# Value projection of a cross-attention layer: two groups at once with the context rows stationary, against one group at a time with a transpose

## Chip, cores and metric

The kernel runs on one core of a Trainium2 chip. The metric is the device time of one execution in microseconds (us); the profile comes from one profiled execution of the same program. The engines are called TensorE (PE, with its weight loads PEld shown apart), VectorE (DVE), ScalarE (ACT), GpSimd (POOL) and SyncE (SP, which issues the DMAs).

## What is computed

The reference adds four layers to an input `x` of 4 batches, 512 rows and 512 columns: a first cross-attention, a ternary layer, a second cross-attention, and a gated MLP whose hidden values are thinned two out of four. The change is in the second cross-attention, which has 16 query heads and 8 key/value heads of 128:

```
q = layernorm(x) @ Wq          # 512 -> 16 heads x 128
k, v = ctx @ Wk, ctx @ Wv      # 256 -> 8 heads x 128, each used by two query heads
attn = softmax(q k^T / sqrt(128) + mask)
x = x + (attn @ v) @ Wo
```

All products are float32. The kernel splits each operand in two halves, a high part rounded to the engine's `fp32r` type and the rest, and computes a product as three matmuls (high x high, high x low, low x high), so one 128-deep step of a product is always three matmuls.

## The kernel before

The batches go in two pairs (`PAIRS`), b = 0 and 1 within a pair. For the second cross-attention the 8 key/value heads are 8 **groups**; a group has two query heads, h = 0 and 1. For each pair the first group is written out, groups 1 to 6 are the six passes of one loop whose body is `group_order(False)`, and the last group (`last_group_order`) is written out together with what comes after it. All five engines walk the same list of steps, each doing its own part of a step, so the order of that list is the order of work on every engine; nothing reorders it. Between engines there are only counting semaphores.

The steps that matter here, with the profile's lines: `K` and `Q` project keys and queries (PE line 636, copied out by ACT at 892, low half by DVE at 950 or 1027). `S` makes one 128-row tile of scores (PE 636), DVE adds the mask and takes the minimum (1043), ACT takes the exponential (843), and `RS` normalises it (DVE 1053, POOL 584). `T` transposes one 128-column strip of the normalised scores by four PE transposes (655) into one of two PSUM banks (the ring "t", banks 4 and 5); ACT writes the high half (861) and DVE the low half (950). `PV` multiplies a strip by the values (PE 762). `Y` is the output projection (PE 636, added to `x` by DVE at 1071). One call of `head` interleaves the T and PV of one head with the S of the head after it, and takes up to five lists of other steps, g0 to g4, to be placed between them. "Head (b, h)" below means such a call.

**The values before.** For each group and batch, step `VT` computes the values transposed: the 128 columns of `Wv` are stationary, the context's 512 rows stream past, 2 context chunks x 3 = 6 matmuls of 512 columns into a bank of the projection ring. DVE copies the bank to `v_tmp` (1031). Step `TV` then turns it with four PE transposes through the ring "t"; ACT and DVE write the two halves into `v_s`. A group has `VT` and `TV` of batch 1 in head (0, 0) and of batch 0, for the next group, in head (1, 1).

**The weights.** SP loads Wq, Wk and Wv of a group in one transfer and Wo in another, into a raw buffer. A split step makes the halves: ACT writes the high half (916), POOL subtracts it for the low half (595). `WK` and `WV` (256 columns each) stand at the end of head (0, 0); `WO` 0 and 1 at the end of head (0, 1); `WQ` 0 and 1 in g0 of head (1, 0), each of these four 512 columns wide. In ACT's part a pending exponential runs only after the next step that isn't a score, so a split can come ahead of it.

The normalised rows of the layer before, `xn`, are dead once they have been transposed at the start of the group loop, until the MLP.

Of the kernel before, what the change touches and what calls it, by code (L numbers as in the profile page):

```python
# [20 lines left out]
F32 = mybir.dt.float32  # L21
F32R = mybir.dt.float32r
# [6 lines left out]
P = 128  # L29
# [60 lines left out]
def first_layers_order(first):  # L90
# [7 lines left out]
    else:  # L98
# [13 lines left out]
def load_qkv():  # L112
    return [("WK",), ("WV",), ("WQ", 0), ("WQ", 1)]


def head(b, h, ahead, g0, g1, g2, g3, g4):

    t, v = [("T", b, h, j) for j in range(NT)], [("PV", b, h, j) for j in range(NT)]
# [5 lines left out]
def group_order(first):  # L124
# [4 lines left out]
    k, v, q0, q1 = load_qkv()  # L129
    k1, v1 = ([], []) if first else ([("K", 1)], [("VT", 1)])  # L130
# [7 lines left out]
def last_group_order():  # L138

    t, v, s = ([[tiles(op, b, h) for h in range(HPG)] for b in (0, 1)] for op in ("T", "PV", "S"))  # L140
# [7 lines left out]
        n[1][0][3], ("VT", 1), v[0][0][2], s[1][0][0], s[1][0][1], t[0][1][0], n[0][1][0], v[0][0][3],  # L148
        t[0][1][1], y[1][1], ("TV", 1), s[1][0][2], s[1][0][3], v[0][1][0], t[0][1][2], n[0][1][1], n[0][1][2],
# [11 lines left out]
def mlp_order(first, last, crossing=False):  # L161
# [95 lines left out]
PER_GROUP = total_moves(group_order(False))  # L257
PER_CHUNK = total_moves(mlp_order(False, False))
PIECES = 2 * 2 + 6 * CHUNKS
W_STEPS = 6 * GROUPS  # L260


def build(nc, x_in, xt_in, ctxt_in, mask_in, wqk0_in, bqk0_in, w0t_in, b0_in,
          wqkv_in, wo_in, wgu_in, wd_in, out):
# [4 lines left out]
    with ExitStack() as es:  # L269
# [21 lines left out]
        xn = sb("xn", [P, 2, NT, D])  # L291
        prob = sb("prob", [P, 2, NT, S])
        raw = sb("raw", [P, 3, 2 * D])
        v_tmp = sb("v_tmp", [P, S])
# [29 lines left out]
        wv, at = half_views(at, KC, DH)  # L324
        k_t, _ = half_views(at, 2, S, low=l0_end)
        assert at + 2 * S == att_at
# [3 lines left out]
        v_s, at = half_views(at + 2 * S, 2, NT, DH)  # L330
# [14 lines left out]
        raw_v = raw_flat[:, nq + nk:nq + 2 * nk].rearrange("p (k n) -> p k n", k=KC)  # L345
        raw_o = raw_flat[:, nq + 2 * nk:nq + 2 * nk + HPG * D].rearrange("p (h n) -> p h n", h=HPG)
        w0_raw, w0_flag = xn[:, 1], prob[:, 0]
        wqk0_raw = v_tmp[:, :].rearrange("p (m c n) -> p m c n", m=2, c=KC)
# [25 lines left out]
        qkv_landed, wo_landed = sem("qkv_landed"), sem("wo_landed")  # L374
# [7 lines left out]
        def run(eng, cnt, steps):  # L382


            for pair in range(PAIRS):
                steps(opening_order() if pair == 0 else crossing_order(), pair)
                steps(first_layers_order(pair == 0) + group_order(True), pair)
# [3 lines left out]
                cnt.after_loop(before, PER_GROUP, GROUPS - 2)  # L391
                steps(last_group_order() + mlp_order(True, False), pair)
# [41 lines left out]
        def _(sp):  # L434
# [21 lines left out]
            def load_qkv(g):  # L456
                sp.dma_start(raw_flat[:, 0:nq + 2 * nk], wqkv_in[bass.ds(g, 1)][0]).then_inc(qkv_landed, 16)

            def load_wo(g):
                sp.dma_start(raw_flat[:, nq + 2 * nk:nq + 2 * nk + HPG * D], wo_in[bass.ds(g, 1)][0]).then_inc(wo_landed, 16)  # L460
# [9 lines left out]
            for pair in range(PAIRS):  # L470
# [40 lines left out]
                load_qkv(0)  # L511
                sp.wait_ge(piece_split, base + 4)
                load_wo(0)
                with sp.Fori(1, GROUPS) as g:
                    split = sp.snap(g * 6 + w_base)
                    sp.wait_ge(w_split, split - 2)
                    stand(sp)
                    load_qkv(g)
                    sp.wait_ge(w_split, split + 2)
                    stand(sp)  # L520
                    load_wo(g)
# [88 lines left out]
        def _(pe):  # L610
# [47 lines left out]
            def steps(order, pair):  # L658
                for e in order:
# [79 lines left out]
                    elif op in ("K", "VT", "Q"):  # L739
                        b = e[1]  # L740
                        pe.wait_ge(w_split, cnt.value("w", made["W" + op[0]]))
# [6 lines left out]
                        else:  # L748
                            args = [(part(wk if op == "K" else wv, c), part(ctx_t, b, c)) for c in range(KC)]
                        products(proj_ps[at["pj"] % 2][:, :], args, xt_ready(b, op == "Q" and h == 0)).then_inc(full["pj"], 1)  # L750
                    elif op == "TV":
                        ready("pj", made["VT", e[1]])
                        claim("t", at["t"])
                        transpose4(at["t"], lambda i: v_tmp[:, i * P:(i + 1) * P])
                    elif op == "PV":
                        b, h, j = e[1:]
# [416 lines left out]
```

## Time and profile before

| | us |
|---|---|
| median of 3 runs (1627.06 to 1628.13) | 1627.92 |
| the profiled execution's own time | 1628.11 |
| its span in the trace | 1626.2 |
| PE busy in the span | 1587.2 |
| VectorE, ScalarE, GpSimd busy | 961.5, 768.7, 611.8 |
| one pass of the group loop | 57.83 |

The profiled execution agrees with the median to 0.2 us; 1.9 us of its time lie outside the span. A PE "busy" time here includes the tail of pipelined matmuls, so the distance from one start to the next, not the length of one instruction, is what an instruction costs in a row of its kind.

### The profile page before, as it was taken

How to read it: one execution, taken by the hardware profiler on the slowest of the kernel's cores; microseconds unless marked ns; L12 is line 12 of the kernel's file. 1: busy time of each engine (PE TensorE's matmuls, PEld its weight loads, DVE VectorE, ACT ScalarE, POOL GpSimd, SP SyncE). 2: the span in 40 equal slices, each digit the busy share in tenths (PEclk: the TensorE clock that was granted, in tenths of full speed). 3: DMA queues.
4: the chain of work that ended last, by engine and by line, in shares of the span. 5: the costliest groups of instructions: out<-in, count | busy, mean ns of one | idle time of the engine just before them, and what ended most of it. 6: DMA issues, size and time to landing. Idle time of an engine off the chain costs nothing.

```text
span 1626.2 us, 23627 instructions
## 1 busy us (share of the span) xinstructions
PE 1587.2 (98%) x7586; PEld 1302.1 (80%) x7586; DVE 961.5 (59%) x2041; ACT 768.7 (47%) x1488; POOL 611.8 (38%) x580
## 2 busy tenths in 40 slices
PE   6999999999999999999899999999999999999998
PEld 5878888888888788888777788888888887888886
DVE  6866566666666564445567666666656664634543
ACT  5565555555555532332346655555555554332321
POOL 4533332332332353453535423323332332742532
PEclk9999999999999999999999999999999999999999
DMA  4001100100100220210230001000000011211101
GB/s 178 30 17 33 33 26 6 32 32 0 32 13 20 72 78 1 77 64 13 68 136 21 32 2 33 32 0 32 32 11 21 13 40 52 78 34 44 64 1 52
DMA packets 18746, 63.41 MB, mean 39 GB/s; under 512 B 1920, under 2 KB 2432, under 8 KB 18560
## 3 DMA queue, kind: packets, MB, share of 16 engines
q1 hardware_dynamic: 18400, 61.35, 11.1%
q10 hardware_dynamic: 288, 1.31, 0.2%
q8 instruction: 34, 0.56, 0.2%
q14 instruction: 24, 0.20, 0.0%
HBM read 58.46 MB, written 4.19 MB: 39 GB/s over the span
## 4 chain that ended last, share of the span: by engine, by line
PE 87%; DVE 4%; ACT 4%; issue 2%; POOL 2%; DMA 0%; POOLq 0%; ACTq 0%; DVEq 0%
PE bank L636 57%; PE bank L762 10%; PE bank L799 10%; PE bank L655 8%; PE bank L731 1%; DVE area L950 1%; ACT xn L881 1%; ACT area L861 1%; ACT area L916 1%; ACT prob L843 1%; POOL x L572 1%; DVE prob L1043 1%; DVE xn L1100 1%; POOL prob L584 0%; POOL area L600 0%
## 5 line engine op out<-in xcount | busy, mean ns | idle before, releaser
L636 PE MATMUL bank<-xt,area 128*128 128x512 f32 x2304 | 538.2, 390 | 1.8 <-DVE prob L1078 1.4
L636 PE MATMUL bank<-area 128*128 128x512 f32 x1968 | 530.4, 405 | 2.4 <-DVE area L950 1.4
L636 PEld LDWEIGHTS bank<-xt,area 128*128 128x128 f32 x2304 | 431.6, 188 | 92.2 <-DVE prob L1078 2.2
L636 PEld LDWEIGHTS bank<-area 128*128 128x128 f32 x1968 | 347.7, 189 | 64.6 <-DVE area L950 2.3
L584 POOL TENSOR_SCALAR prob<-prob,srec,any_valid 128x512 f32<-128x512 f32 x256 | 195.5, 769 | 505.5 <-DVE srec L1053 504.2
L950 DVE TENSOR_TENSOR area<-bank,area 128x512 fp32r<-128x512 f32 x400 | 272.2, 689 | 182.9 <-ACT area L861 174.3
L595 POOL TENSOR_TENSOR area<-raw,area 128x512 fp32r<-128x512 f32 (+2 forms) x144 | 220.7, 1551 | 167.1 <-ACT area L916 166.8
L843 ACT ACTIVATE prob<-prob,smin 128x512 f32<-128x512 f32 x256 | 185.0, 723 | 194.1 <-DVE smin L1043 194.1
L762 PE MATMUL bank<-area 128*128 128x512 f32 x768 | 219.1, 394 | 3.1 <-DVE area L950 3.1
L861 ACT ACTIVATE area<-bank 128x512 fp32r<-128x512 f32 x304 | 177.2, 588 | 94.8 <-PE bank L655 94.8
L1078 DVE TENSOR_TENSOR prob<-bank,xn 128x512 f32<-128x512 f32 x64 | 44.2, 691 | 261.0 <-ACT xn L920 258.5
L600 POOL TENSOR_TENSOR area<-prob,area 128x512 fp32r<-128x512 f32 x64 | 109.3, 1736 | 227.7 <-ACT area L931 227.7
L799 PE MATMUL bank<-area 128*128 128x512 f32 x768 | 178.0, 390 | 1.1 <-POOL area L600 0.8
L1043 DVE CUSTOM_DVE_ANT_0 prob<-bank,mask_add 128x512 f32<-128x512 f32 x256 | 172.9, 677 | 2.6 <-PE bank L636 2.4
L655 PE MATMUL bank<-ident,prob 128*128 128x128 f32 x1088 | 163.6, 275 | 10.9 <-POOL prob L584 4.3
L762 PEld LDWEIGHTS bank<-area 128*128 128x128 f32 x768 | 142.2, 188 | 39.5 <-DVE area L950 10.5
L655 PEld LDWEIGHTS bank<-ident,prob 128*128 128x128 f32 x1088 | 134.7, 141 | 48.3 <-POOL prob L584 6.5
L799 PEld LDWEIGHTS bank<-area 128*128 128x128 f32 x768 | 144.0, 188 | 32.4 <-POOL area L600 2.1
L920 ACT ACTIVATE xn<-bank 128x512 f32<-128x512 f32 x64 | 38.1, 596 | 220.2 <-PE bank L636 220.2
L1071 DVE TENSOR_TENSOR x<-bank,x 128x512 f32<-128x512 f32 x192 | 128.2, 686 | 18.4 <-PE bank L799 13.4
L1027 DVE SCALAR_TENSOR_TENSOR area<-bank,area 128x512 fp32r<-128x512 f32 x64 | 44.3, 692 | 143.0 <-ACT area L892 143.0
L892 ACT ACTIVATE area<-bank 128x512 fp32r<-128x512 f32 x96 | 57.1, 595 | 131.1 <-PE bank L636 131.0
(79 smaller groups left out, 1117.1 us busy)
## 6 DMA issues: line engine op xcount, KB each, us to landing
raw<-in_L_ffn_w_gate_up SPq DMA_DIRECT2D x32, 512.0 KB, 3.3
raw<-in_L_xattn_Wqkv SPq DMA_DIRECT2D x16, 768.0 KB, 4.3
raw<-in_L_xattn_Wo SPq DMA_DIRECT2D x16, 512.0 KB, 3.3
raw<-in_L_ffn_w_down SPq DMA_DIRECT2D x16, 512.0 KB, 3.4
raw<-in_x_cols SPq DMA_DIRECT2D x8, 512.0 KB, 6.9
x<-in_x SPq DMA_DIRECT2D x4, 1024.0 KB, 8.4
out<-x SPq DMA_DIRECT2D x8, 512.0 KB, 2.8
raw<-in_ctx_cols SPq DMA_DIRECT2D x4, 512.0 KB, 3.7
```

What stands on the lines that cost most here:

```text
L584: pool.tensor_scalar(prob[:, u, i, :], prob[:, u, i, :], srec[:, u, i:i + 1], any_valid[:, b:b + 1], ALU.mult, ALU.mult).then_inc(norm_don ...
L595: pool.tensor_tensor(dst[1], src, dst[0].bitcast(F32), ALU.subtract)\
L600: pool.tensor_tensor(h_t[1][:, e[1], r], h_f[:, r, :], h_t[0][:, e[1], r].bitcast(F32), ALU.subtract).then_inc(h_split, 1)
L636: last = nc.tensor.matmul(dst, w, m, start=(k, i) == (0, 0), stop=(k, i) == (len(pairs) - 1, 2))
L655: last = nc.tensor.transpose(tr_ps[n % 2][:, i * P:(i + 1) * P], src(i), ident[:, :])
L762: last = nc.tensor.matmul(o_ps[:, :], w, m, start=(j, k) == (0, 0), stop=(j, k) == (NT - 1, 2))
L799: last = nc.tensor.matmul(bank[RINGS["yf"][at["yf"] % 4]][:, :], w, v, start=(k, m) == (0, 0), stop=(k, m) == (NR - 1, 2))
L843: nc.scalar.activation(prob[:, u, i, :], prob[:, u, i, :], ACT.Exp, bias=smin[:, u, i:i + 1], scale=-1.0, accum_out=ssum[:, u, i:i + 1]).t ...
L861: nc.scalar.activation(dst[0], src, ACT.Copy).then_inc(hi_done, 1)
L950: V.tensor_tensor(dst[1], src, dst[0].bitcast(F32), ALU.subtract).then_inc(bump, amount)
L1043: V.tensor_tensor_reduce(out=prob[:, u, i, :], in0=score_ps[at["s"] % 2][:, :], in1=mask_add[:, b, :], scale=1.0, scalar=MIN_START, op0=AL ...
L1071: V.tensor_tensor(x[:, b, i, :], src, x[:, b, i, :], ALU.add).then_inc(taken[ring], 1)
```

## The change

The values of **two** groups are made at once and already in the layout that `PV` wants. Step `V` (b, k) takes 128 context rows as stationary operand and streams the 256 columns of two groups' `Wv` past: for each of two row tiles 2 chunks x 3 = 6 matmuls of 256 columns, 12 per step, into the two halves of one bank of the ring "t". ACT and DVE write the two halves of the result straight into `v_all`, which lies where `xn` lay. `VT`, `TV` and the DVE copy are gone. The loop body is now an even and an odd group, run twice per pair, and groups 0, 1, 6 and 7 are written out. Batch 1 gets its two `V` steps in head (0, 0) of an even group (for a pair's first group the first of them stands ahead of it), batch 0 in head (1, 1) of an odd group (at the start, in the first layers); the other heads of these kinds have nothing in their place. `WV` is split once per two groups, 512 columns wide; `WO` moves from the end of head (0, 1) to g0 of head (1, 0), ahead of `WQ`. SP's loads follow: queries and keys per group, values per two groups, output weights per group.

On PE, in a written-out group's head (1, 1) of the first pair (`bank4`, `bank5` are the ring "t", `bank0`, `bank1` the projections, `bank2`, `bank3` scores, `bank6` PV, `bank7` Y), before:

```order
L636 MATMUL bank2<-area 128x512 x3
L636 MATMUL bank0<-area 128x512 x6
L762 MATMUL bank6<-area 128x512 x3
L655 MATMUL bank4<-ident,prob 128x128 x4
L636 MATMUL bank3<-area 128x512 x3
L636 MATMUL bank7<-area 128x512 x6
L762 MATMUL bank6<-area 128x512 x3
L636 MATMUL bank1<-xt,area 128x512 x12
L762 MATMUL bank6<-area 128x512 x3
L655 MATMUL bank5<-ident,v_tmp 128x128 x4
L636 MATMUL bank7<-area 128x512 x6
```

and now, in the odd group 1 (line numbers are those of the changed file, 653 for 636, 672 for 655, 785 for 762):

```order
L653 MATMUL bank2<-area 128x512 x3
L653 MATMUL bank4<-area 128x256 x12
L785 MATMUL bank6<-area,v_all 128x512 x3
L672 MATMUL bank5<-ident,prob 128x128 x4
L653 MATMUL bank3<-area 128x512 x3
L653 MATMUL bank7<-area 128x512 x6
L785 MATMUL bank6<-area,v_all 128x512 x3
L653 MATMUL bank0<-xt,area 128x512 x12
L785 MATMUL bank6<-area,v_all 128x512 x3
L653 MATMUL bank4<-area 128x256 x12
L653 MATMUL bank7<-area 128x512 x6
```

The six wide matmuls and, later, four transposes have become two rows of twelve narrow ones.

On ACT, from the end of head (0, 1) into head (1, 0) of the first group, before (916 is a split's high half, 861 a transposed strip's, 843 an exponential):

```order
L898 ACTIVATE area<-bank6 128x512
L916 ACTIVATE area<-raw 128x512 x2
L861 ACTIVATE area<-bank5 128x512
L861 ACTIVATE area<-bank4 128x512
L843 ACTIVATE prob,ssum<-prob,smin 128x512
L916 ACTIVATE area<-raw 128x512
L843 ACTIVATE prob,ssum<-prob,smin 128x512
L916 ACTIVATE area<-raw 128x512
L861 ACTIVATE area<-bank5 128x512
L892 ACTIVATE area<-bank0 128x512
```

and now (941, 884 and 866 are those lines):

```order
L921 ACTIVATE area<-bank6 128x512
L884 ACTIVATE area<-bank5 128x512
L884 ACTIVATE area<-bank4 128x512
L866 ACTIVATE prob,ssum<-prob,smin 128x512
L941 ACTIVATE area<-raw 128x512
L866 ACTIVATE prob,ssum<-prob,smin 128x512
L941 ACTIVATE area<-raw 128x512 x3
L884 ACTIVATE area<-bank5 128x512
L915 ACTIVATE area<-bank0 128x512
```

The two `WO` splits stood ahead of the head's first two strips; now they stand behind them, around the second exponential, and ahead of the `WQ` splits and the third strip.

```diff
...
-        ("Q", 0, 0), ("LN", 1), ("VT", 0), s[0][0][0], s[0][0][1], ("TV", 0), xt[1][0], n[0][0][0], s[0][0][2], xt[1][1],
-        n[0][0][1], s[0][0][3], xt[1][2], n[0][0][2], ("Q", 0, 1), n[0][0][3], xt[1][3], ("VT", 1),
+        ("Q", 0, 0), ("LN", 1), ("V", 0, 0), s[0][0][0], s[0][0][1], ("V", 0, 1), xt[1][0], n[0][0][0], s[0][0][2], xt[1][1],
+        n[0][0][1], s[0][0][3], xt[1][2], n[0][0][2], ("Q", 0, 1), n[0][0][3], xt[1][3], ("V", 1, 0),
...
-    o = head(0, 0, (0, 1), [], k1, v1, [("Q", 1, 0)], [("TV", 1), *yp[0], k, v])
-    o += head(0, 1, (1, 0), [], yp[1], yp[2], [("Q", 1, 1)], [*yp[3], ("WO", 0), ("WO", 1)])
-    o += head(1, 0, (1, 1), [q0, q1], [("K", 0)], [y[0][0]], [("Q", 0, 0)], [y[0][1]])
-    o += head(1, 1, (0, 0), [], [("VT", 0)], [y[0][2]], [("Q", 0, 1)], [("TV", 0), y[0][3]])
+    v1 = [[], []] if odd else [[] if first else [("V", 1, 0)], [("V", 1, 1)]]
+    v0, wv = ([[("V", 0, 0)], [("V", 0, 1)]], [("WV",)]) if odd else ([[], []], [])
+    o = head(0, 0, (0, 1, odd), [], k1, v1[0], [("Q", 1, 0)], [*v1[1], *yp[0], ("WK",), *wv])
+    o += head(0, 1, (1, 0, odd), [], yp[1], yp[2], [("Q", 1, 1)], yp[3])
+    o += head(1, 0, (1, 1, odd), [("WO", 0), ("WO", 1), ("WQ", 0), ("WQ", 1)], [("K", 0)], [y[0][0]], [("Q", 0, 0)], [y[0][1]])
+    o += head(1, 1, (0, 0, odd), [], v0[0], [y[0][2]], [("Q", 0, 1)], [*v0[1], y[0][3]])
...
-        n[1][0][3], ("VT", 1), v[0][0][2], s[1][0][0], s[1][0][1], t[0][1][0], n[0][1][0], v[0][0][3],
-        t[0][1][1], y[1][1], ("TV", 1), s[1][0][2], s[1][0][3], v[0][1][0], t[0][1][2], n[0][1][1], n[0][1][2],
+        n[1][0][3], v[0][0][2], s[1][0][0], s[1][0][1], t[0][1][0], n[0][1][0], v[0][0][3],
+        t[0][1][1], y[1][1], s[1][0][2], s[1][0][3], v[0][1][0], t[0][1][2], n[0][1][1], n[0][1][2],
...
-                with eng.Fori(1, GROUPS - 1) as g:
-                    before = cnt.loop(eng.snap(g - 1), PER_GROUP)
-                    steps(group_order(False), pair)
...
+                with eng.Fori(1, GROUPS // 2 - 1) as g:
+                    before = cnt.loop(eng.snap(g - 1), PER_TWO)
+                    steps(group_order(False, False) + group_order(False, True), pair)
...
-                    elif op == "TV":
-                        ready("pj", made["VT", e[1]])
+                    elif op == "V":
+                        b, k = e[1:]
+                        pe.wait_ge(w_split, cnt.value("w", made["WV"]))
                         claim("t", at["t"])
-                        transpose4(at["t"], lambda i: v_tmp[:, i * P:(i + 1) * P])
+                        for i in range(2):
+                            rows = slice((2 * k + i) * P, (2 * k + i + 1) * P)
+                            last = products(tr_ps[at["t"] % 2][:, 2 * i * DH:2 * (i + 1) * DH],
+                                            [(part(ctx_t, b, c, rows), part(wv, c)) for c in range(KC)])
+                        last.then_inc(full["t"], 1)
...
-                    elif op == "VT":
-                        dve.wait_ge(full["pj"], cnt.value("pj", at["pj"] + 1))
-                        V.tensor_copy(v_tmp[:, :], proj_ps[at["pj"] % 2][:, :]).then_inc(taken["pj"], 1)
...
```

## Rows read from the trace of the kernel before

**Rows 1.** The page: the span; busy time, share and instructions of each engine.

```profile
span 1626.2 us, 23627 instructions
...
PE 1587.2 (98%) x7586; PEld 1302.1 (80%) x7586; DVE 961.5 (59%) x2041; ACT 768.7 (47%) x1488; POOL 611.8 (38%) x580
```

**Rows 2.** Windows: one middle group of the loop; the header names the columns.

```profile
core 0: us, PE busy (x) PEld busy (x) DVE busy (x) ACT busy (x) POOL busy (x), PEclk, DMA share, GB/s
...
402.62:460.45 57.83, 57.65 (x290) 47.50 (x289) 35.88 (x87) 31.02 (x67) 18.69 (x23) 1.00 0.07 23
```

**Rows 3.** Chain of waits: start and length in us, what.

```profile
434.75 0.43 PE bank L655 x4
...
439.98 2.06 PE bank L636 x9
```

**Rows 4.** Timeline, PE: parts of head (1,0), then of head (1,1).

```profile
177.42 0.94 PE L636 MATMUL bank<-area 128*128 128x512 f32 x3
178.56 0.50 PE L762 MATMUL bank<-area 128*128 128x512 f32 x1 [0.19 <-DVE area L950]
...
185.77 2.88 PE L636 MATMUL bank<-xt,area 128*128 128x512 f32 x12
...
190.54 0.60 PE L655 MATMUL bank<-ident,prob 128*128 128x128 f32 x4
...
192.02 0.94 PE L636 MATMUL bank<-area 128*128 128x512 f32 x3
192.80 0.86 PE L762 MATMUL bank<-area 128*128 128x512 f32 x3
```

**Rows 5.** Waits of the whole run: total us, times, longest.

```profile
PE bank L762 <- DVE area L950: 3.1, 16, 0.3
```

**Rows 6.** Waits of PE, 80 to 120 us.

```profile
PE bank L655 <- POOL prob L584: 2.2, 3, 1.0
PE bank L655 <- DVE area L950: 0.6, 1, 0.6
```

**Rows 7.** Waits of PE, 518 to 560 us.

```profile
PE bank L636 <- DVE area L950: 0.7, 1, 0.7
PE bank L762 <- DVE area L950: 0.4, 2, 0.3
```

**Rows 8.** Lines by form: the transposes of TV, a plain weight load.

```profile
L799 PEld LDWEIGHTS bank<-area 128*128 128x128 f32 x768 | 144.0, 188 | 32.4 <-POOL area L600 2.1 <-DVE x L1071 0.7
...
L655 PE MATMUL bank<-ident,v_tmp 128*128 128x128 f32 x128 | 19.1, 272 | 0.0
```

**Rows 9.** Timeline, weight loads at the end of TV: start, length, what.

```profile
434.81 0.14 PEld L655 LDWEIGHTS bank<-ident,v_tmp 128*128 128x128 f32 x1
434.92 0.19 PEld L636 LDWEIGHTS bank<-area 128*128 128x128 f32 x1
...
435.02 0.42 PEld L636 LDWEIGHTS bank<-area 128*128 128x128 f32 x2
```

**Rows 10.** Timeline, ACT at head (1,0): the WO splits, the copies behind.

```profile
176.14 1.16 ACT L916 ACTIVATE area<-raw 128x512 fp32r<-128x512 f32 x2 [0.77 <-PE bank L636]
177.20 1.10 ACT L861 ACTIVATE area<-bank 128x512 fp32r<-128x512 f32 x2
```

**Rows 11.** Timeline: POOL's WQ splits; ACT's first exponential of head (1,1).

```profile
180.56 2.54 POOL L595 TENSOR_TENSOR area<-raw,area 128x512 fp32r<-128x512 f32 x2 [1.19 <-ACT area L916]
...
193.14 0.72 ACT L843 ACTIVATE prob<-prob,smin 128x512 f32<-128x512 f32 x1 [0.24 <-DVE smin L1043]
```

**Rows 12.** Chain of waits in the first layers: WV split, bias adds.

```profile
55.09 0.75 POOL area L595
55.84 4.03 POOL x L572 x4
```

**Rows 13.** DMA, 205 to 490 us: the queues; an issue, us to landing.

```profile
q1 hardware_dynamic: 1296, 5.77, 6.3%
...
raw<-in_L_xattn_Wo SPq DMA_DIRECT2D x5, 512.0 KB, 3.3
```

More of the change, by code:

```diff
@@ L289, in build @@
         rstd = sb("rstd", [P, 2, NT])
-        xn = sb("xn", [P, 2, NT, D])
+        with nc.sbuf_tensor("xn", [P, 2, NT, D], F32) as xn:
+            pass
+        v_all = sb("v_all", [P, 2, 2, NT * 2 * DH], F32R)
         prob = sb("prob", [P, 2, NT, S])
         raw = sb("raw", [P, 3, 2 * D])
-        v_tmp = sb("v_tmp", [P, S])
+        wqk0_raw = sb("wqk0_raw", [P, 2, KC, P])[:, :, :, :]
         xt = sb("xt", [P, 2, 2, KD, S], F32R)
@@ L329, in build @@
         assert at == l0_end
-        v_s, at = half_views(at + 2 * S, 2, NT, DH)
+        wv, at = half_views(at + 2 * S, KC, 2 * DH)
+        v_s = [v_all[:, :, k] for k in range(2)]
         wo, at = half_views(at, HPG, D)
@@ L510, in _ @@
                 sp.wait_ge(piece_split, base + 3)
-                load_qkv(0)
+                load_qk(0, 0)
+                load_v(0)
                 sp.wait_ge(piece_split, base + 4)
[L513 to L516, printed above, removed]
+                load_wo(0, 0)
+                with sp.Fori(0, GROUPS // 2 - 1) as two:
+                    split = sp.snap(two * W_TWO + w_base)
+                    sp.wait_ge(w_split, split + 4)
                     stand(sp)
-                    load_qkv(g)
-                    sp.wait_ge(w_split, split + 2)
+                    load_qk(two, 1)
+                    sp.wait_ge(w_split, split + 7)
                     stand(sp)
-                    load_wo(g)
+                    load_wo(two, 1)
+                    sp.wait_ge(w_split, split + 9)
+                    stand(sp)
+                    load_qk(two + 1, 0)
+                    load_v(two + 1)
+                    sp.wait_ge(w_split, split + 13)
+                    stand(sp)
+                    load_wo(two + 1, 0)
+                sp.wait_ge(w_split, w_base + 3 * W_TWO + 4)
+                load_qk(GROUPS // 2 - 1, 1)
+                sp.wait_ge(w_split, w_base + 3 * W_TWO + 7)
+                load_wo(GROUPS // 2 - 1, 1)
                 fw = base + 4
@@ L759, in steps @@
                         ready("t", made["t", j])
-                        ops = three(part(v_s, b, j), part(p_t, j % 2))
+                        cols = slice((2 * j + odd) * DH, (2 * j + odd + 1) * DH)
+                        ops = three(part(v_s, b, cols), part(p_t, j % 2))
                         for k, (w, m) in enumerate(ops):
@@ L811, in tile_halves @@
                 return part(att_t[e[1]], e[2]), src
[L812 to L813 removed]
+            if op == "V":
+                return part(v_s, e[1], slice(e[2] * S, (e[2] + 1) * S)), src
             return part(p_t, e[3] % 2), src
@@ L1149 @@
     gu = gu.reshape(2, KD, P, CHUNKS, P, NR).transpose(3, 5, 2, 0, 1, 4).reshape(CHUNKS, NR, P, 2 * KD * P)
-    qkv = [np.asarray(inputs[f"L1_xattn_W{m}"]) for m in "qkv"]
-    qkv = [w.reshape(-1, P, GROUPS, w.shape[1] // GROUPS).transpose(2, 1, 0, 3).reshape(GROUPS, P, -1) for w in qkv]
-    wo = np.asarray(inputs["L1_xattn_Wo"]).reshape(GROUPS, HPG, DH, D).transpose(0, 2, 1, 3).reshape(GROUPS, DH, HPG * D)
+    two = GROUPS // 2
+    q, k = (np.asarray(inputs[f"L1_xattn_W{m}"]) for m in "qk")
+    q, k = (w.reshape(-1, P, two, 2, w.shape[1] // GROUPS).transpose(2, 3, 1, 0, 4).reshape(two, 2, P, -1) for w in (q, k))
+    v = np.asarray(inputs["L1_xattn_Wv"]).reshape(-1, P, two, 2 * DH).transpose(2, 1, 0, 3).reshape(two, P, -1)
+    wo = np.asarray(inputs["L1_xattn_Wo"]).reshape(two, 2, HPG, DH, D).transpose(0, 1, 3, 2, 4).reshape(two, 2, DH, HPG * D)
     laid = {
```

75 lines of the change are left out of this document (38 added, 37 removed), and 6 rows, old and new, of the table MOVES.

## The prediction

> **What bounds the kernel now.** I read the page first. TensorE is busy for 98% of the span, VectorE for 59% [rows 1]. That alone does not prove a bound, so I looked at the windows of one pass of the group loop: 57.83 us, in which TensorE has 290 matmuls and is busy for 57.65, at a granted clock of 1.00, the 2.4 GHz level, while VectorE has 21.95 us idle, ScalarE 26.81 and GpSimd 39.14 [rows 2]. The chain of waits in that stretch is almost nothing but TensorE [rows 3]. So inside the loop the time is the number of matmuls times their pace, plus what few waits there are. Of those one repeats: the first PV of head (1, 0) waits for VectorE [rows 4, 5]. At the start of a pair's loop and at its end TensorE does wait, for some 3 us and 1 us [rows 6, 7]; there the other engines set the pace.
>
> **What is removed.** VT is 6 matmuls of 512 columns. In the chain 9 such matmuls take 2.06 us, 0.229 each [rows 3], so VT takes 1.37. TV's four transposes take 0.43 there (0.44 in most places), 0.109 each. Eight groups, two batches and two pairs make 32 of each, which the 128 transposes in the lines confirm [rows 8]: 32 x (1.37 + 0.44) = 58.0 us of TensorE. The 32 copies on VectorE lie beside TensorE's work and are worth nothing by themselves.
>
> **What is added.** There are 32 steps V (4 pairs of groups, 2 batches, 2 halves, 2 pairs of batches), each of 12 matmuls of 256 columns: 384 in all. They stream the same number of columns as the 192 that go. No row of before has a matmul of 256 columns, so its pace is bounded by the two widths that are there. From below, half of the 512's pace: 0.1145 us, hence V = 1.37 and 44.0 us in all. From above, in the main forecast, a straight line between 0.109 for 128 columns and 0.229 for 512: 0.109 + 128 x 0.120/384 = 0.149, hence 57.2 us. But the line takes the 0.109 of the transposes as caused by their columns, and the single weight loads speak against that. After the last transpose one load of an fp32r operand starts at 434.92 and the next at 435.02 [rows 9], as close as the transposes are, while the loads themselves are written as 0.14 and 0.19 long. So about 0.11 is what a 128-column weight load needs before the next can follow, whatever comes after it, and it is hidden under a matmul of that length or more. A matmul of 256 columns is then just about balanced with its load. I take 0.122, a little above the half and above the load's 0.11, for what two streams in close balance cost each other: V = 1.46, 46.8 us in all. Removed and added make -11.2 us, with bounds -14.0 and -0.8.
>
> **The wait that goes.** In head (1, 0) the three score matmuls at 177.42 are followed by PV at 178.56, 1.14 us later; in head (1, 1) the same pair stands 0.78 apart [rows 4]. The 0.36 are lost because ScalarE does the two WO splits at 176.14, until 177.30, and only then the strip's copy at 177.20 [rows 10], which VectorE and then PV need. With WO behind the first two strips ScalarE is free when the first strip's transposes end. Head (1, 1) has its second scores 1.48 after its first transpose (192.02 against 190.54) and four transposes take 0.60 [rows 4], so in head (1, 0) that is near 176.6 (177.42 - 1.48 + 0.60), 0.6 before 177.20, which is more than the 0.36. The wait stands in all six passes of both pairs (12 of the 16 of its row [rows 5]): 12 x 0.36 = -4.3 us; the other bound is nothing, if VectorE's output add, which stands ahead of it, holds the strip back instead.
>
> What pays for it is late in head (1, 0). The third strip's copy and GpSimd's work now come behind four splits. By head (1, 1), which has no splits, the first exponential starts 2.60 and ends 3.32 after the head's first transpose (193.14 against 190.54) [rows 4, 11]. Then ScalarE makes the first half of WO, 0.6, and GpSimd follows at 1.27 each [rows 11]: all four are done at about 9.0 after the head's start. The first who needs the last of them is Q at 185.77, 9.8 after the head's start, and 9.5 without the wait [rows 4]. So 0.4 to 0.5 us of cover remain where there were 2.7 (GpSimd's two WQ halves end at 183.10 [rows 11]). I cost the move at nothing beside the gain, by that cover.
>
> **Smaller terms.** In the first layers WV is 512 columns instead of 256. Its POOL part, 0.75 us, stands in the chain right ahead of the bias adds [rows 12]; at 1.27 [rows 11] that chain grows by 0.5 per pair, +1.1 with rounding up for ScalarE (bounds 0 and 1.5). At the start of a pair's loop the new order puts four V (5.8 us) where two VT and two TV stood (3.6). TensorE waits there for about 3 us [rows 6], so most of the added 2.2 is hidden; but ScalarE, whose exponentials are in that chain, has two more copies of 0.6 and loses a WV split of 0.4. I take 1.0 of 2.2 as paid: -1.2 per pair, -2.4 in all (bounds -3.2 and 0). In a pair's last group the reverse happens: VT and TV leave, 1.8 us, from a stretch that already waits for 1.1 [rows 7], so I take 0.7 of it as turning into wait: +1.4 in all (bounds 0 and 3.6). Heads that lose their V step lose cover, too: in an even head (1, 1) the next head's first transpose comes 1.8 us earlier than it does now; VectorE and GpSimd have the idle time for it [rows 2], and I charge nothing. Where instead V is in g2, an exponential stands behind V's copy on ScalarE, with over 6 us of matmuls until its row is needed.
>
> The transfers are no term. SP issues a few more, each a group ahead of its split, and the queues from 205 to 490 us are busy for 6.3% [rows 13].
>
> **The sum.** The profiled execution took 1628.1 (span 1626.2 and 1.9 outside), 0.2 above the median. 1628.1 - 58.0 + 46.8 - 4.3 + 1.1 - 1.0 = 1612.7; I say **1613**. With every term at its low end it is 1606.6; with the pace at 0.149, no gain at the start and the whole loss at the end, about 1627.
>
> **Rivals.**
>
> *The weight load sets the pace.* If a matmul can't follow faster than the 0.188 us which a plain weight load is shown to take [rows 8], V is 2.26 us and the 384 cost 72.2: 1628.1 - 58.0 + 72.2 - 4.3 + 1.1 - 1.0 = 1638, slower. It decides from a pace of 0.162, where the gains are used up. For it: weight loads have 1302 us busy already [rows 1], and the change doubles their number for the values while the columns stay the same. Against it: two loads of the same kind started 0.10 apart [rows 9], and transposes run at 0.109 with loads of 0.14. By the Trainium skill (Perfetto Trace Analysis, "Identifying the Most-Contended Engine") a TensorE is to be judged by the busy share of its weight loads and not by that of its matmuls, and by that rule a change which adds loads without saving columns is a loss, as in this rival. The overlap in the single loads speaks against taking that share as a price here. Chance 0.09.
>
> *The narrow matmul keeps a fixed part.* With the line's 0.149 the rest stays: 1628.1 - 58.0 + 57.2 - 4.3 + 1.1 - 1.0 = 1623. The change then saves the transposes and pays nearly all of it back. Chance 0.13.
>
> *The cover at head (1, 0) is used up.* If ScalarE's four splits or GpSimd's subtractions come 1.0 us later than I count, Q waits 0.6 in each of 14 groups: +8.4, so 1621. For it: the thin slack, and spans of GpSimd are rough. Chance 0.13.
>
> *The longer body doesn't stay on chip.* Between 205 and 490 us no instruction queue appears among the queues [rows 13], so the body of one group is held. Should one of two groups not be, each pair has one jump back; bounded by the 3.3 us that a transfer of 512 KB takes to land [rows 13], that is +6.6 at most, 1619. The Trainium skill (Runtime: NRT & Kernel Launch, "Instruction fetch mechanics") says that a jump outside the pages held stops the engine until they are fetched. No row here shows such a stop. Chance 0.05.
>
> **How the numbers follow.** The forecast has 0.60, the rivals 0.09, 0.13, 0.13 and 0.05. The range reaches from the low end of all terms, 1607, to 1625, over the fixed part, the used-up cover and the jump; what it leaves out is the weight-load rival and tails. 0.2% is 3.3 us, about what can be told from no change. All cases but the weight load are faster by more than that; of their 0.91 I give 0.03 to a pace near the upper bound together with other losses, which ends within 0.2%, and 0.01 to worse: faster 0.87, same 0.03, slower 0.10.
>
> **What would show it.** In the profile after: the starts of the 12 matmuls of a V, 0.122 apart (0.115 to 0.149; 0.19 in the first rival); V = 1.46 us in the chain; no wait of the first PV in head (1, 0), and none of Q there; a pair of passes of 2 x 57.83 - 4 x 0.35 - 2 x 0.36 = 113.5 us; PE's waits near 80 to 120 us down by about 1.2. The prediction is wrong if the pace is above 0.15, or if waits of TensorE for the ring "t" appear ahead of V.

## The result, and the profile after

The changed kernel takes 1619.8 us (median of 6 runs, 1618.1 to 1620.7) against 1627.45 for the kernel before (6 runs beside it), 7.6 us less. The recorded ratio is 0.9959, 95% interval 0.9949 to 0.9969; the two medians alone give 0.9953. Forecast were 1613 and 15 us less; the range of 1607 to 1625 holds the result. The profiled execution took 1619.53.

The page after, for [rows 1]: TensorE's busy time is 13.1 us lower, the span only 8.5.

```profile
span 1617.7 us, 22755 instructions
...
PE 1574.1 (97%) x7650; PEld 1301.1 (80%) x7650; DVE 945.9 (58%) x2009; ACT 771.3 (48%) x1480; POOL 610.9 (38%) x572
```

Windows of two groups in the middle of the first pair, before and then after (columns as in [rows 2]): 115.66 became 113.22, with no idle time of TensorE left.

```profile
171.18:286.84 115.66, 115.29 (x578) 94.99 (x577) 71.84 (x173) 62.11 (x133) 37.45 (x45) 1.00 0.07 23
```

```profile
170.32:283.54 113.22, 113.22 (x586) 94.70 (x585) 69.98 (x169) 62.48 (x132) 37.20 (x44) 1.00 0.07 24
```

The chain of waits after has V itself (start and length; L653 x12 with 256 columns at this place):

```profile
108.30 1.45 PE bank L653 x12
```

The timeline of TensorE at head (1, 0), which answers to the first three of [rows 4]: scores and PV now stand 0.78 apart (176.58, 177.36), as in head (1, 1), and were 1.14 apart; PV takes 0.68 until the next transposes, and took 0.80 with the wait.

```profile
176.58 0.94 PE L653 MATMUL bank<-area 128*128 128x512 f32 x3
177.36 0.85 PE L785 MATMUL bank<-area,v_all 128*128 128x512 f32 x3
178.04 0.60 PE L672 MATMUL bank<-ident,prob 128*128 128x128 f32 x4
```

So the loop gained what was foreseen. What the sum missed most is at one place in the second pair: the jump back of the loop over pairs of groups. The chain of waits there:

```profile
1114.34 2.84 PE bank L653 x18
...
1117.29 0.06 DVEq L390
1117.35 2.85 issue
1120.19 0.07 DVEq L390
1120.27 2.26 issue
1122.53 0.70 DVE area L975
...
1123.28 1.65 PE bank L785 x3
...
1125.78 3.35 PE bank L653 x9
```

Line 390 is the loop. VectorE's sequencer ("DVEq") takes the jump at 1117.29, and its next instruction starts at 1122.53. Between them stand two pieces of "issue", 2.85 and 2.26 us, in which it waits for nothing that the profile shows. TensorE's timeline gives its share: PV waits 3.84 us.

```profile
1123.28 1.65 PE L785 MATMUL bank<-area,v_all 128*128 128x512 f32 x3 [3.84 <-DVE area L975]
```

In the DMA view of 1112 to 1132 us the only traffic is three instruction fetches, 0.02 MB; by the trace they start at 1118.3, 1120.8 and 1123.2.

```profile
q14 instruction: 3, 0.02, 0.4%
```

And the windows from 1118 (PEclk is the column ahead of the DMA share) show that the stop costs twice. The granted clock falls to 0.50, the 1.2 GHz level, during the 3.84 us of waiting, and about 5 us of TensorE's work behind them run at it.

```profile
1118.00:1123.00 5.00, 1.44 (x9) 0.87 (x7) 0.47 (x1) 0.84 (x2) 0.00 (x0) 0.86 0.01 3
1123.00:1128.00 5.00, 4.72 (x13) 3.84 (x14) 3.50 (x10) 2.16 (x5) 0.62 (x1) 0.50 0.01 2
1128.00:1133.00 5.00, 5.00 (x30) 4.32 (x30) 2.05 (x5) 2.35 (x6) 0.92 (x2) 0.96 0.00 0
```

Against the kernel before, the distance from the Q of head (1, 1) to the Q of the head (0, 0) behind it grows here by 7.56 us; at the same place in the first pair it grows by 1.04, for the V that is new there. The stop costs 6.5 us. The first pair's jump, near 318 us, costs nothing.

### The profile page after: what moved, and what is told of

Its sections match the earlier page's. It is cut to its first block, busy times and chain, and to the rows that moved or that the text cites. A ratio compares the mean times of both kernels' runs of the same rounds, so it can differ in the third digit from the quotient of the medians.

```text
span 1617.7 us, 22755 instructions
## 1 busy us (share of the span) xinstructions
PE 1574.1 (97%) x7650; PEld 1301.1 (80%) x7650; DVE 945.9 (58%) x2009; ACT 771.3 (48%) x1480; POOL 610.9 (38%) x572
## 4 chain that ended last, share of the span: by engine, by line
PE 88%; DVE 4%; ACT 3%; issue 2%; POOL 2%; DMA 0%; POOLq 0%; DVEq 0%; ACTq 0%
PE bank L653 58%; PE bank L785 10%; PE bank L822 10%; PE bank L672 8%; PE bank L748 1%; ACT xn L904 1%; DVE area L975 1%; POOL x L589 1%; DVE xn L1122 1%; POOL prob L601 0%; DVE prob L1065 0%; ACT area L884 0%; POOL area L617 0%; DVE x L1090 0%; DVE bn L1010 0%
## 5 line engine op out<-in xcount | busy, mean ns | idle before, releaser
L653 PE MATMUL bank<-xt,area 128*128 128x512 f32 x2304 | 538.4, 390 | 1.8 <-DVE prob L1100 1.4
L653 PE MATMUL bank<-area 128*128 128x512 f32 (+1 forms) x2160 | 530.9, 384 | 2.3 <-DVE area L975 1.4
L653 PEld LDWEIGHTS bank<-xt,area 128*128 128x128 f32 x2304 | 431.3, 188 | 93.0 <-DVE prob L1100 2.2
L653 PEld LDWEIGHTS bank<-area 128*128 128x128 f32 x2160 | 363.1, 189 | 60.3 <-DVE area L975 2.3
L975 DVE TENSOR_TENSOR area<-bank,area 128x512 fp32r<-128x512 f32 x368 | 252.7, 690 | 199.0 <-ACT area L884 183.7
L612 POOL TENSOR_TENSOR area<-raw,area 128x512 fp32r<-128x512 f32 (+2 forms) x136 | 220.1, 1638 | 192.4 <-ACT area L941 191.7
L785 PE MATMUL bank<-area,v_all 128*128 128x512 f32 x768 | 218.7, 394 | 4.7 <-DVE area L975 4.7
L884 ACT ACTIVATE area<-bank 128x512 fp32r<-128x512 f32 x272 | 159.5, 589 | 116.1 <-PE bank L672 116.1
L822 PE MATMUL bank<-area 128*128 128x512 f32 x768 | 178.0, 390 | 0.8 <-POOL area L617 0.8
L785 PEld LDWEIGHTS bank<-area,v_all 128*128 128x128 f32 x768 | 142.5, 188 | 36.9 <-DVE area L975 7.3
L822 PEld LDWEIGHTS bank<-area 128*128 128x128 f32 x768 | 143.9, 188 | 32.1 <-POOL area L617 2.1
L915 ACT ACTIVATE area<-bank 128x512 fp32r<-128x512 f32 x96 | 57.1, 594 | 102.8 <-PE bank L653 102.8
```

The source lines that it names most:

```text
L612: pool.tensor_tensor(dst[1], src, dst[0].bitcast(F32), ALU.subtract)\
L653: last = nc.tensor.matmul(dst, w, m, start=(k, i) == (0, 0), stop=(k, i) == (len(pairs) - 1, 2))
L785: last = nc.tensor.matmul(o_ps[:, :], w, m, start=(j, k) == (0, 0), stop=(j, k) == (NT - 1, 2))
L822: last = nc.tensor.matmul(bank[RINGS["yf"][at["yf"] % 4]][:, :], w, v, start=(k, m) == (0, 0), stop=(k, m) == (NR - 1, 2))
L884: nc.scalar.activation(dst[0], src, ACT.Copy).then_inc(hi_done, 1)
L975: V.tensor_tensor(dst[1], src, dst[0].bitcast(F32), ALU.subtract).then_inc(bump, amount)
```

## Experiments

**The loop written out.** Is it the jump, or does something else hold VectorE there?

```diff
-                with eng.Fori(1, GROUPS // 2 - 1) as g:
-                    before = cnt.loop(eng.snap(g - 1), PER_TWO)
+                for two in range(1, GROUPS // 2 - 1):
...
-                cnt.after_loop(before, PER_TWO, GROUPS // 2 - 2)
```

> The changed kernel with the two passes of the loop over pairs of groups written out, so that no engine jumps back there; nothing else is altered. Theory A (the jump back of VectorE's loop body costs 6.5 to 7.5 us in the second pair of batches, where VectorE stands still for 4.6 us while instructions are fetched, and TensorE then runs at half clock): that stretch is gone, and the time is 1619.8 - 6.5 to - 7.5 = 1612.3 to 1613.3. Rival B (VectorE stands still for another reason at that place, such as a transfer or a semaphore that comes late, and the jump only lies beside it): the stretch stays, 1619 to 1620.

Measured: 1612.78 us, ratio to before 0.9912 (0.9899 to 0.9926). The step that grew by 7.56 grows by 1.06. Theory A holds: without the jump there is no stop. The time is then the forecast's, in part by luck, as the terms at the end show.

**Moving the loop body in VectorE's stream.** Why is the second pair's jump dear and the first one free, with the same body?

```diff
+            for _ in range(32):
+                stand(dve)
```

> The changed kernel with 32 idle instructions of VectorE at the start of its program, long before the loop; they shift the place of VectorE's loop body in its instruction stream and nothing else. Theory A1 (the jump is dear in the second pair and free in the first because the body lies otherwise against the blocks of 8 KB in which the trace shows instructions fetched: it touches one block more in the second pair): the shift moves both bodies so that neither touches the further block; no stall in either pair, 1612.3 to 1613.3. Rival A2 (the jump is dear in the second pair for what surrounds it there, wherever the body lies): the stall stays in the second pair alone, 1619.8.

> As the run with 32 idle instructions, with 96 of them. Theory A1: now the bodies of both pairs touch one block more, VectorE stands still at the jump back in both (near 317 and 1117 us), and the time is 1619.8 + 6.5 = 1626, about that of the kernel before; bound 1624 to 1627.5. Rival A2: the stall stays in the second pair alone, 1619.8.

Measured: 1618.02 and 1618.26, the stop in the second pair only. Neither theory was tested: the idle instructions did not reach the chip. VectorE has the same records in both traces, and the fetches stand at the same places. The runs serve as two repeats of the changed kernel: ratios 0.9946 and 0.9949 beside its 0.9959.

Laid beside VectorE's records, though, the fetches tell more. Queue 14 serves other engines, too, so a fetch is put down to VectorE by its place alone. Those of its stream come within a few records of the 191st, 447th, 575th, 703rd: one point in 128, at the 63rd of them. The loop body has 306 records, so it contains two or three such points, depending on where it begins. Real instructions move it:

```diff
+            for k in range(32):
+                V.memset(marks[:, 16 + k:17 + k], 0.0)
```

> The 32 and 96 idle instructions of the runs before never reached the chip: VectorE has the same number of records there, and its instruction fetches stand at the same places. Here 32 real ones, fills of an unused column, stand at the start of VectorE's program, where it waits for input from 1.1 to 5.5 us. Theory A1, sharper: in the trace a fetch comes each time that VectorE's stream passes its 63rd, 191st, 319th ... instruction, one in 128; the loop body of 306 holds two such points in the first pair (it begins 52 ahead of the first of them) and three in the second (it begins 1 ahead), and a jump back is dear when it holds three, which is so below 50. With 32 more, the first pair's body begins 20 ahead of a point and the second's 97: the stall moves from 1117 us to 317 us, and the time stays near 1619 (1617.5 to 1621). Rival A2 (what surrounds the second pair's jump): the stall stays at 1117 us, 1619. Rival A3 (a body of this length is near a limit by its length alone): both stall, or as before.

> As the run before with 64 fills. Theory A1: the first pair's body begins 116 ahead of a point of fetching, the second's 65: neither holds three, no stall at either jump back, 1612.0 to 1613.5 as with the loop written out. Rivals A2 and A3: the stall stays at 1117 us, 1619 to 1620.

Measured: 1614.83 (0.9928, 0.9913 to 0.9943) with 32 and 1613.15 (0.9915, 0.9902 to 0.9929) with 64. Counted from VectorE's records (a loop's body once) and the starts of the fetches:

| kernel, pair | body begins at record | points in the body | the loop's second pass fetches at (us) |
|---|---|---|---|
| changed, 1 | 395 | 2 | none |
| changed, 2 | 1470 | 3 | 1118.3, 1120.8, 1123.2, 1171.4, 1219.3 |
| 32 more, 1 | 427 | 3 | 318.6, 321.2, 326.0, 374.6, 420.8 |
| 32 more, 2 | 1502 | 2 | none |
| 64 more, 1 | 459 | 2 | none |
| 64 more, 2 | 1534 | 2 | none |

The stop went where A1 said in each of four jumps: into the first pair and out of the second with 32, out of both with 64. A2 and A3 fall. The chain with 64 shows the second pair's jump passing unseen:

```profile
1114.48 2.82 PE bank L653 x18
1117.31 0.44 PE bank L672 x4
1117.75 0.70 PE bank L653 x3
1118.44 0.44 PE bank L672 x4
```

The time with 32 was missed by some 4 us, since the stop is cheaper in its new place. The chain there has one long piece of issue, not two:

```profile
317.59 0.07 DVEq L390
317.66 2.94 issue
320.61 0.07 DVEq L390
320.68 0.05 issue
320.73 0.70 DVE area L975
```

and TensorE's timeline and the windows behind it show a wait of 1.75 us and a clock that stays at 1.00:

```profile
321.48 0.97 PE L785 MATMUL bank<-area,v_all 128*128 128x512 f32 x3 [1.75 <-DVE area L975]
```

```profile
317.00:322.00 5.00, 3.25 (x19) 2.42 (x18) 2.40 (x6) 1.19 (x2) 0.00 (x0) 1.00 0.01 3
322.00:327.00 5.00, 5.00 (x29) 4.16 (x29) 3.20 (x10) 3.72 (x9) 0.77 (x1) 1.00 0.00 2
```

The place explains the difference. In the changed kernel the body begins one record ahead of a point, so VectorE needs the next block at once and stops twice; with 32 more it has 20 instructions before the next point, and stops once. The step grows by 2.0 us there for 6.5.

The Trainium skill (Runtime: NRT & Kernel Launch, "Instruction fetch mechanics") says that instructions come in blocks of 256, two of which are held, and that a jump to code outside them stops the engine until it is fetched. The stop agrees with the trace. The size of a fetch does not for VectorE: its points are 128 instructions apart, and queue 14 brings 8 KB at a time (here 6 for 0.05 MB), while queue 8 brings 16 KB (8 for 0.13), as the DMA view of the changed kernel from 200 to 484 us shows. Here the measurement decides. Two held blocks of 256 are not ruled out by it: with bounds at every second point (records 191, 447, 703 and so on) the two bodies that stopped lie in three blocks and the four others in two, so these six jumps can't tell that from the count of points.

```profile
q8 instruction: 8, 0.13, 0.2%
q14 instruction: 6, 0.05, 0.1%
```

**The pace of a 256-column matmul.**

```diff
-                            last = products(tr_ps[at["t"] % 2][:, 2 * i * DH:2 * (i + 1) * DH],
-                                            [(part(ctx_t, b, c, rows), part(wv, c)) for c in range(KC)])
+                            for m in range(2):
+                                last = products(tr_ps[at["t"] % 2][:, (2 * i + m) * DH:(2 * i + m + 1) * DH],
+                                                [(part(ctx_t, b, c, rows), part(wv, c, slice(m * DH, (m + 1) * DH)))
+                                                 for c in range(KC)])
```

> The changed kernel with each matmul of V, 256 columns, as two of 128 columns with the same stationary rows loaded for each: 768 matmuls for 384, the same columns and the same result. It shows which of the two streams paces V. Theory L (a weight load of 128 columns paces a matmul that is narrower than it, at 0.108 to 0.111 us): two take 0.22 for 0.119, V takes 2.6 instead of 1.43, and 32 V cost 37 us more: 1657. Rival C (columns alone pace it, 0.06 us for 128): no change, 1620. Rival W (the 0.188 of a plain weight load): V 4.5 us, 1718.

Measured: 1652.98 us, 1.0161 of before (1.0142 to 1.0180), 33 us above the changed kernel. TensorE's timeline (24 matmuls of 128 columns and then 6 of 512, until the transposes at 209.96):

```profile
205.87 4.25 PE L653 MATMUL bank<-area 128*128 128x128 f32 x30
209.96 0.60 PE L672 MATMUL bank<-ident,prob 128*128 128x128 f32 x4
```

4.09 less 6 x 0.229 is 2.72, or 0.113 for each of the 24; from start to start the median is 0.110. Theory L holds: a matmul of 128 columns with a load of its own costs hardly less than one of 256 (0.119 from start to start in the changed kernel). Halving the columns saved 8% of the time of one. The change's 256 columns are about the narrowest stream that still pays for its load. Every matmul here has a load of its own, so the load and a fixed price of the same size per matmul are not told apart. The 33 us are fewer than the 37 expected: a V costs 1.25 to 1.3 more in most places, but the four at the start of a pair's loop only 2.8 together, and the stop is 1.15 cheaper in this trace.

**The place of WO.** Undone in the changed kernel, then done alone in the kernel before:

```diff
-    o += head(0, 1, (1, 0, odd), [], yp[1], yp[2], [("Q", 1, 1)], yp[3])
-    o += head(1, 0, (1, 1, odd), [("WO", 0), ("WO", 1), ("WQ", 0), ("WQ", 1)], [("K", 0)], [y[0][0]], [("Q", 0, 0)], [y[0][1]])
+    o += head(0, 1, (1, 0, odd), [], yp[1], yp[2], [("Q", 1, 1)], [*yp[3], ("WO", 0), ("WO", 1)])
+    o += head(1, 0, (1, 1, odd), [("WQ", 0), ("WQ", 1)], [("K", 0)], [y[0][0]], [("Q", 0, 0)], [y[0][1]])
```

> The changed kernel with the two WO splits back at the end of head (0, 1), ahead of head (1, 0)'s strips, where they stood before the change. Theory: the first PV of head (1, 0) waits 0.36 us again in 12 of the 14 loop and written-out passes and 0.2 to 0.4 in the other two, 4 to 5 us in all: 1619.8 + 4.3 = 1624.1 (1622.8 to 1625), the stall at 1117 us as it was. Rival (with TV's copies gone, ScalarE is early enough for the splits to hide there): no change, 1619.8.

Measured: 1624.91 (0.9989 of before, 0.9980 to 0.9998), 5.1 above the changed kernel. The wait is back in TensorE's timeline:

```profile
176.22 0.94 PE L653 MATMUL bank<-area 128*128 128x512 f32 x3
177.50 0.93 PE L785 MATMUL bank<-area,v_all 128*128 128x512 f32 x3 [0.33 <-DVE area L975]
```

> The kernel before with one part of the change alone: WO's two splits moved from the end of head (0, 1) to g0 of head (1, 0), ahead of WQ. Theory: the 0.36 us wait of head (1, 0)'s first PV goes in 12 passes, -4.3 us: 1627.1 - 4.3 = 1622.8 (1621.8 to 1624). Rival (the wait goes over to the third strip or to Q, whose splits now come later, as there is less cover with VT and TV in the way): 1626 to 1628.

Measured: 1621.22 against 1626.68 (0.9964, 0.9950 to 0.9977), 5.5 less. In the waits of the whole run the row of [rows 5] fell from 16 times to 4:

```profile
PE bank L762 <- DVE area L950: 0.9, 4, 0.3
```

The distance between Q steps falls by 0.50 in 12 heads, 6.0 in all (5.5 net, as another step of most passes grows by 0.05): the wait costs the 0.36 between scores and PV and another 0.11 between PV's start and the transposes behind it. Both runs give more than the 4.3 expected. By itself this move of two steps is worth most of what the whole change brought.

**The start of a pair's loop.** The timelines of TensorE, before and then after, from Q(0, 0) to Q(0, 1), lines left out between:

```profile
79.87 1.62 PE L636 MATMUL bank<-xt,area 128*128 128x512 f32 x6
...
88.76 0.66 PE L655 MATMUL bank<-ident,xn 128*128 128x128 f32 x4 [0.56 <-DVE area L950]
...
90.36 0.94 PE L636 MATMUL bank<-xt,area 128*128 128x512 f32 x3
```

```profile
80.13 1.62 PE L653 MATMUL bank<-xt,area 128*128 128x512 f32 x6
...
88.40 0.63 PE L672 MATMUL bank<-ident,xn 128*128 128x128 f32 x4 [0.31 <-DVE v_all L975]
...
90.97 0.65 PE L672 MATMUL bank<-ident,xn 128*128 128x128 f32 x4 [1.09 <-DVE v_all L975]
...
92.57 2.99 PE L653 MATMUL bank<-xt,area 128*128 128x512 f32 x12
```

10.49 us became 12.44, and another 0.57 is lost in the group behind it: 2.5 per pair. The second transposes wait 1.09 for a slot of the ring "t" that V (0, 1) holds. Two other places for V (0, 1):

```diff
-        ("Q", 0, 0), ("LN", 1), ("V", 0, 0), s[0][0][0], s[0][0][1], ("V", 0, 1), xt[1][0], n[0][0][0], s[0][0][2], xt[1][1],
-        n[0][0][1], s[0][0][3], xt[1][2], n[0][0][2], ("Q", 0, 1), n[0][0][3], xt[1][3], ("V", 1, 0),
+        ("Q", 0, 0), ("LN", 1), ("V", 0, 0), s[0][0][0], s[0][0][1], xt[1][0], n[0][0][0], s[0][0][2], xt[1][1],
+        n[0][0][1], s[0][0][3], xt[1][2], n[0][0][2], ("Q", 0, 1), n[0][0][3], xt[1][3], ("V", 0, 1), ("V", 1, 0),
```

> The changed kernel with one step moved in the first layers: V (0, 1) stands right ahead of V (1, 0), behind the four transposes XT of batch 1, and not ahead of them. Theory D (at the start of each pair's loop V (0, 1) holds a slot of the ring t until ScalarE and VectorE have copied it, and the transposes behind it wait for that slot): 1 to 2.2 us less in each pair, the stall of the jump back as it was, 1615.5 to 1618. Rival E (that stretch is short of TensorE time or of ScalarE's, wherever V stands): 1619 to 1620.5.

```diff
-        ("Q", 0, 0), ("LN", 1), ("V", 0, 0), s[0][0][0], s[0][0][1], ("V", 0, 1), xt[1][0], n[0][0][0], s[0][0][2], xt[1][1],
+        ("Q", 0, 0), ("LN", 1), ("V", 0, 0), ("V", 0, 1), s[0][0][0], s[0][0][1], xt[1][0], n[0][0][0], s[0][0][2], xt[1][1],
```

> The changed kernel with one step moved in the first layers: V (0, 1) right behind V (0, 0) and ahead of the first two scores. Theory F (at the start of a pair's loop V (0, 1) is paid because its copies stand behind exponentials on ScalarE while it holds a slot of the ring t, for which the second transposes XT wait until 90.97 us in the chain): ahead of the scores its copies come ahead of the first exponential, the XT start up to 1.9 earlier, and 1 to 1.9 us less are paid per pair: 1616 to 1618, the stall at 1117 us as it was. Rival E (the stretch is short of TensorE time itself, 2.1 us more of matmuls per pair): no change, 1619 to 1620.5. Rival G: V (0, 1) now keeps the first scores, and with them the exponentials, back by its 1.43 us, which are then paid again: 1620 to 1622.

Measured: late 1620.66 (0.9959, 0.9946 to 0.9973), no gain; early 1617.21 (0.9944, 0.9930 to 0.9957), which the runs alone can't tell from no change. With V late, in the second pair, the first stretch is 1.19 shorter and the one from Q (0, 1) to the next Q 1.63 longer: V's own matmuls have moved over, and 0.4 is lost, so theory D falls in this form. In the trace with V early the first stretch is 0.6 shorter in each pair, less than the 1 to 1.9 of theory F. Its waits in 80 to 98 us, after the change and then with V early:

```profile
PE bank L672 <- DVE v_all L975: 1.4, 2, 1.1
```

```profile
PE bank L672 <- DVE v_all L975: 0.6, 1, 0.6
PE bank L653 <- DVE smin L1065: 0.5, 1, 0.5
```

The wait for the slot more than halves, and 0.5 of it comes back as a wait of the scores. F's mechanism is there, at 0.6 of the low end of its range, with rival G's beside it.

Is it TensorE's time or the copies that set this stretch? Half the matmuls left out of the first two V:

```diff
-        ("Q", 0, 0), ("LN", 1), ("V", 0, 0), s[0][0][0], s[0][0][1], ("V", 0, 1), xt[1][0], n[0][0][0], s[0][0][2], xt[1][1],
+        ("Q", 0, 0), ("LN", 1), ("V", 0, 0, 1), s[0][0][0], s[0][0][1], ("V", 0, 1, 1), xt[1][0], n[0][0][0], s[0][0][2], xt[1][1],
...
-                        b, k = e[1:]
+                        b, k, *less = e[1:]
...
-                        for i in range(2):
+                        for i in range(1 if less else 2):
```

> The changed kernel with the second half left out of the first two V steps of each pair, V (0, 0) and V (0, 1) in the first layers: 6 matmuls each for 12, their copies as before; so values of two of the four row tiles are not computed for batch 0 in a pair's groups 0 and 1. 12 matmuls at 0.119 are 1.43 us of TensorE in each pair. Theory P (at the start of a pair's loop V's time on TensorE is paid almost whole, since the waits there come from chains that V itself begins): 1.2 to 1.43 less per pair, 1616.9 to 1617.5. Rival H (the copies of V on ScalarE and VectorE pace the stretch and TensorE waits for them anyway): 0 to 0.4 per pair, 1619 to 1619.8.

The runs leave this open: 1617.87 (0.9943, 0.9929 to 0.9956) lies near the changed kernel's two repeats, 1618.0 and 1618.3, and between the numbers of theory P and rival H. The trace decides. In the second pair the stretch from Q (0, 0) to Q (0, 1) takes 12.44 for 12.45 in the changed kernel, with 1.43 us of matmuls fewer. Waits have taken their place, in TensorE's timeline:

```profile
888.72 0.63 PE L672 MATMUL bank<-ident,xn 128*128 128x128 f32 x4 [1.03 <-DVE v_all L975]
...
891.29 0.66 PE L672 MATMUL bank<-ident,xn 128*128 128x128 f32 x4 [1.10 <-DVE v_all L975]
```

The chain over ScalarE's and VectorE's copies sets these starts, as rival H has it, and theory P falls for these two V. In the first pair the same two waits stand:

```profile
88.61 0.63 PE L672 MATMUL bank<-ident,xn 128*128 128x128 f32 x4 [1.03 <-DVE v_all L975]
...
91.18 0.93 PE L672 MATMUL bank<-ident,xn 128*128 128x128 f32 x4 [1.09 <-DVE v_all L975]
```

Both start 0.21 later than in the changed kernel, as Q (0, 0) does (0.20). But behind them 1.6 us are lost up to the second Q from there, and that is the clock. The windows of 8 us in the first pair and in the second:

```profile
88.00:96.00 8.00, 6.30 (x25) 4.97 (x26) 5.76 (x16) 5.20 (x12) 1.70 (x3) 0.79 0.01 3
888.00:896.00 8.00, 6.19 (x33) 4.77 (x34) 5.87 (x16) 5.26 (x13) 2.16 (x3) 1.00 0.00 0
```

In the first pair TensorE is at the lower level for some 3 us; after the change it is at 1.00 there. In the second pair the same waits left it at 1.00, so they alone do not decide, and what does is not shown. With V late the clock falls in the first pair, too (0.65 from 88 to 92), and the two stretches lose 1.9 there for the 0.4 of the second pair.

**Both edits that helped, together.**

> The changed kernel with both edits that helped: 64 fills at the start of VectorE's program (no stall at either jump back) and V (0, 1) ahead of the first two scores. If the two add: 1613.15 less the 2.0 to 2.6 us that the second gave: 1610.5 to 1611.2, below both kernels and below each edit alone. If they don't: 1613.

Measured: 1611.42 us, 0.9904 of before (0.9889 to 0.9919). In the trace the two add, at 0.6 us per pair for V early and 6.5 for the stop. It beats both kernels, but misses the expected 1610.5 to 1611.2 by 0.2: that took 2.0 to 2.6 for V early from run times, and the trace gives 1.2. Against the 64 fills alone the intervals overlap.

## Why the prediction was right and wrong

- **The pace of V: right.** 0.122 us per matmul and 1.46 per V were forecast; the rows give 0.119 from start to start and 1.45. 32 V cost 46.4, not 46.8. The weight-load rival (1638) and the fixed part (1623) fall; the run with 128 columns fits the reason, too: a matmul with its own load does not come below about 0.11. The weight-load rival's count was off: it left out TV's 128 loads, and the change adds 64 to 7586, while their busy time stays (1301.1 for 1302.1).
- **The wait at head (1, 0): right in mechanism, small in size.** 12 x 0.36 = 4.3 should have been 12 x 0.50 = 6.0. The step read the spacing of scores and PV alone; the wait also stretched PV by 0.11. The used-up cover did not occur: no wait of Q stands in the loop.
- **The pair of passes: right.** 113.5 forecast, 113.2 measured.
- **WV in the first layers: right.** From the first transposes of `xn` to the first Q of a pair's loop it takes 26.31 us for 25.80, and 27.78 for 27.22 in the second pair: 0.5 per pair, 1.1 in all. The POOL part in the chain is 1.30 for 0.75.
- **The start of a pair's loop: the step that took 1.0 of 2.2 as paid failed.** 2.5 per pair are paid. The waits of [rows 6] were read as idle time into which matmuls fit. They are ends of a chain over ScalarE and VectorE, and V lengthens that chain with its copies and its hold on a slot: +0.6 in all where -2.4 stood. TensorE's waits from 80 to 120 us fell from 3.0 to 2.5 and not by 1.2. That the copies set the starts is shown for the first two V of a pair, not for the other two.
- **The last group: right.** Its own VT and TV, 1.81 us, stood between Q (1, 0) and Q (1, 1), and this distance falls from 22.40 to 21.33 in both pairs. So 0.7 per pair turned into wait, +1.5 in all for +1.4; a new wait of 0.51 stands there:

```profile
502.04 0.66 PE L672 MATMUL bank<-ident,prob 128*128 128x128 f32 x4 [0.51 <-POOL prob L601]
```

- **The jump back: the step that priced it failed, and it decided the result.** The forecast left it out, and the rival on the longer body had 0.05 and at most 3.3 us for a jump, bounded by the landing of one 512 KB transfer. One jump in two stopped, at 6.5 us: two fetches in sequence, 2.85 and 2.26, and then half clock. (In the six other traces with this stop and V at 256 columns it is 5.7 to 7.1; in the cheaper ones TensorE is at the lower level for less time.) That the rival's 1619 comes near the result is luck: it counted two stops of 3.3. The bound failed because it took the fetch as one transfer and gave no price to what TensorE does after a long wait. "No instruction queue in 205 to 490 us" was read as the body of one group being held. That was so for 158 records of VectorE and said nothing of 306.

With the measured terms the sum is 1628.1 - 58.0 + 46.4 - 6.0 + 1.1 + 0.6 + 1.5 = 1613.7, beside 1612.8 and 1613.2 of the two kernels without a stop; with the stop it is 1620.2 for the 1619.5 of the profile. The 0.7 between them is no more than the changed kernel varies by itself: in three traces of it the first transposes of `xn` start at 53.1 to 54.0 us. That the forecast's 1612.7 agrees so well with the kernels without a stop is luck in part: V and the wait gained 2.1 more than counted, and the start of the pairs' loops cost 3.0 more. The forecast's high end, "about 1627", adds up to 1627.7.

What stays open: the runs show that three points in the body make the jump dear and two do not, for one length of body and six jumps. What exactly is kept was not measured, and no body of another length, or of another engine, was moved.

## What to carry to other kernels

When a change lengthens a loop's body, count each engine's instructions in it and look for instruction fetches behind the jump back in the trace: whether the jump stopped depended here on where the body of 306 VectorE instructions happened to begin (the body of 158 never stopped), so any edit ahead of the loop can bring the stop or remove it. Idle time of TensorE at a stage's start is room for more matmuls only if the new step's copies and buffers stay out of the chain that makes it idle. Price a single long wait with the slow stretch behind it, not only with its own length.

## What the runs showed of the hardware

- VectorE's instruction fetches come at one point in 128 of its instructions, 8 KB each, and each stop for one at a jump lasted 2.3 to 3.1 us.
- Behind a wait of 3.84 us TensorE's granted clock was 0.50 for the next 5 us; behind one of 1.75 us it stayed at 1.00. In the run with half the matmuls left out of two V, two waits of 1.03 and 1.09 us, one soon after the other, were followed by the lower level in the first pair, and two of 1.03 and 1.10 at the same place of the second pair were not.
- An fp32r matmul of 128 columns with its own weight load takes 0.110 us, of 256 columns 0.119, and of 512 0.229.
